# A recommender tower on one core: VectorE's sums of a slice as two of 64 columns instead of four of 32

## The chip, the cores and the metric

The program runs on one core of one Trainium2 chip. The metric is the device time of one execution in microseconds (us), taken as the median of several runs; one more execution was profiled. The core has a matrix engine (TensorE, PE in the profile; its weight loads are PEld), three engines for elementwise work (VectorE or DVE, ScalarE or ACT, GpSimd or POOL) and SyncE (SP), which here only issues transfers. Each engine works through its own list of instructions in order, and they meet at semaphores. TensorE writes into PSUM, which is divided into banks of 512 fp32 columns.

## The reference, cut to what matters

For 1024 samples, 39 embeddings of 16 numbers are gathered and go through three layers that multiply fields pairwise; the layers' results, summed over the 16 dimensions, feed a small network of three matrix products.

```python
def _cin_layer(X0, Xi, W, b):
    H = W.shape[0]
    F0_, Fi = (X0.shape[1], Xi.shape[1])
    Wr = W.reshape(H, F0_, Fi)
    return jnp.einsum('hjk,bjd,bkd->bhd', Wr, X0, Xi) + b[None, :, None]
...
for W, b in Ws:
    Xi = _cin_layer(X0, Xi, W, b)
    res.append(Xi.sum(axis=2))
...
h = jnp.maximum(h @ W_top1 + b_top1, 0.0)
h = jnp.maximum(h @ W_top2 + b_top2, 0.0)
y = h @ W_top3
```

The change touches the second of the three layers: for each sample b and dimension d, the 128 outputs h are the sum over the 39 fields j of x0[b, j, d] times a matrix product y_j[b, h].

## The kernel before

The samples are worked in eight chunks of 128 (c = 0 to 7). A chunk of the second layer has sixteen **slices**, one per dimension (d = 0 to 15), with the samples on the partitions. In a slice TensorE makes the 39 products y_j as ten **groups** (g = 0 to 9) of four fields each, the last of three. A group is three matmuls of 512 columns (L1046 to L1048: high by high, high by low and low by high part, since fp32 is split in two), and it goes into one of four PSUM banks, the `ring`. Group g of the whole sequence takes the bank of the group four before it, so TensorE waits, ahead of L1046, until that group has been read: for `act_group` where ScalarE read it, for `dve_unit` where VectorE did.

```python
e, b = (d, g - RING) if g >= RING else (d - 1, g - RING + GROUPS)
if b in ACT_GROUPS[e]:
    after(pe, act_group, scaled(c, e, b))
else:
    after(pe, dve_unit, summed(c, e, DVE_BEFORE[e][b + 1]))
```

ScalarE reads groups 0, 2, 4, 5, 7 and 9 and writes each field, multiplied by x0, as a term of its own into `terms` (L665). VectorE reads groups 1, 3, 6 and 8, and adds its sixteen fields up into two further terms (L852 and L856 begin them, L860 goes on). So a slice leaves 23 + 2 = 25 terms of 128 columns; `terms` is kept twice, for even and odd slices. Group 0 of a slice thus takes the bank of VectorE's group 6 of the slice before, group 2 that of its group 8, group 5 that of group 1, and group 7 that of group 3.

The 25 terms of a slice are summed by VectorE during the next slice, `sum_terms` (L803 to L819), by TENSOR_REDUCE at L815 over the terms for a stretch of columns. The table `SUM_AFTER` (L52) says behind which of VectorE's groups which part stands, and `SUM_PARTS` (L53) into how many parts the 128 columns are cut. The first part waits for ScalarE's and VectorE's terms of the slice before; the last part counts up `x2_done`. For that count ScalarE and VectorE wait ahead of the next slice but one, since their copy of `terms` must be free, and SyncE waits for it ahead of writing four slices to memory (`x2_write`, L348). Behind that write SyncE's queue has the loads of the next pair tiles.

Other work stands on TensorE between the groups, at places written out by hand in tables (`G_AT`, `Z2_PLACES`, `X0T_AT`, `L0_AT`): matmuls of the first layer for the next half chunk (L944 to L946, behind groups 3 and 5 of a slice, behind 7 and 9 in slice 0 and 6 and 8 in slice 8, and none in slices 7 and 15), and from chunk 1 on the third layer and the network of the chunk before (L957, L976, L985, L1023) and transposes (L1007). VectorE also makes the low half of a split (L766) and sums of the first layer (L777) at two places each in a chunk. All orders are fixed in the program; there is no scheduler.

Of the kernel before, what the change touches and what calls it, by code (L numbers as in the profile page):

```python
# [9 lines left out]
def build_tower(nc, dense_ctx, ids, tables, W_top1, b_top1, W_top2, b_top2, W_top3, W0, b0, W1, b1, W2, b2, out):  # L10
# [38 lines left out]

    TERMS = [ACT_BEFORE[d][GROUPS] + 2 for d in range(D)]  # L50

    SUM_AFTER = {1: (0,), 3: (1, 2), 6: (3,)}  # L52
    SUM_PARTS = 4  # L53
    SUM_WIDTH = H // SUM_PARTS

    def scaled(c, d, g):
# [72 lines left out]
    with ctx:  # L129
# [583 lines left out]
        def _(dve):  # L713
# [47 lines left out]
            def step(c, odd, layer1, following, previous, mlp, gathers):  # L761
# [41 lines left out]
                def sum_terms(e, part):  # L803

                    d = e % D
                    if part == 0:
                        after(dve, act_group, scaled(c, e, GROUPS - 1))
                        after(dve, dve_unit, summed(c, e, DVE_BEFORE[d][GROUPS]))
                        if d % (D // QUARTERS) == 0:
                            q = d // (D // QUARTERS)  # L810
                            chunk = c if e >= 0 else c - 1
                            after(dve, x2_out[q % 2], 32 * chunk + 16 * (q // 2))
                    h = slice(SUM_WIDTH * part, SUM_WIDTH * (part + 1))
                    a = slice(h.start // 2, h.stop // 2)
                    last = nc.vector.tensor_reduce(  # L815
                        twos(x2_s[:, d % X2_SLOTS, h]),
                        terms[:, d % 2, a, 0:TERMS[d], :].rearrange("p a t b -> p a b t"), AX.X, ALU.add)
                    if part == SUM_PARTS - 1:
                        last.then_inc(x2_done, 1)  # L819
# [11 lines left out]
                for d in range(D):  # L831
# [8 lines left out]
                    for g in range(GROUPS):  # L840
# [23 lines left out]
                        if d or previous:  # L864
                            for part in SUM_AFTER.get(g, ()):
                                sum_terms(d - 1, part)
                if previous and not layer1:
                    for part in range(SUM_PARTS):
                        sum_terms(-1, part)
# [280 lines left out]
```

## Time and profile before

| what | us |
|---|---|
| median of three runs (1358.30 to 1364.53) | 1363.24 |
| the profiled execution | 1361.18 |
| its span, first to last instruction | 1359.4 |
| TensorE busy | 1270.5 |
| VectorE busy | 1086.4 |
| ScalarE busy | 1038.6 |
| GpSimd busy | 885.6 |

The span is one execution; some 1.8 us lie around it. Busy time is the union of an engine's instructions, and TensorE's includes overlapped, modelled ends of matmuls, so 93% does not tell whether it waited. The wait lists and the timelines tell that. In a timeline consecutive instructions of the same kind are merged into one line, with the start of the first, the time from there to the end of the last, and the count.

### The profile page before, as it was taken

Reading aid. Unit: us, or ns where it says so; the run is one execution under the profiler, and the core shown is the slowest. Engines: PE = TensorE matmul, PEld = TensorE weight load, DVE = VectorE, ACT = ScalarE, POOL = GpSimd, SP = SyncE. Lnnn points to the kernel's source line nnn. Section 1 sums busy time; section 2 is a strip of 40 time slices with the busy share of each in tenths; the row PEclk is TensorE's granted clock in tenths of the full one; section 3 lists DMA queues with packets and bytes.
Section 4 is the critical chain, followed back from the end, with each engine's and each line's share of the span. In section 5 each row is a group of like instructions: output and inputs, shape, how many; then the busy total and the mean of one; then the engine's idle time right before and its main releaser. Section 6 shows DMA issues by size and latency. Waiting matters only on the chain.

```text
span 1359.4 us, 23231 instructions
## 1 busy us (share of the span) xinstructions
PE 1270.5 (93%) x6037; PEld 1043.7 (77%) x6037; DVE 1086.4 (80%) x2693; ACT 1038.6 (76%) x3353; POOL 885.6 (65%) x655
## 2 busy tenths in 40 slices
PE   2269999999999999999999999999999999999998
PEld 2247777788878788788877788787887888788876
DVE  3058999878888888878888888978788788888992
ACT  2228988788778878788778887888778887788772
POOL 6677777887678777787668867687668644463000
PEclk9669999999999999999999999999999999999998
DMA  6243223421224223322124223322224212231000
GB/s 225 40 116 74 64 64 77 93 72 43 58 68 95 53 68 73 89 55 65 48 73 94 62 53 76 81 57 61 60 66 103 65 44 57 69 81 26 16 17 16
DMA packets 71022, 92.39 MB, mean 68 GB/s; under 512 B 31681, under 2 KB 53698, under 8 KB 69602
## 3 DMA queue, kind: packets, MB, share of 16 engines
q1 hardware_dynamic: 60742, 87.75, 25.1%
q0 software_dynamic: 9984, 2.58, 2.3%
q8 instruction: 53, 0.87, 0.3%
q14 instruction: 87, 0.71, 0.2%
q10 hardware_dynamic: 156, 0.48, 0.1%
HBM read 21.03 MB, written 10.95 MB: 24 GB/s over the span
## 4 chain that ended last, share of the span: by engine, by line
PE 84%; DVE 6%; POOL 3%; issue 3%; ACT 2%; DMA 1%; SPq 0%; ACTq 0%; DVEq 0%; POOLq 0%
PE ring L1046 20%; PE ring L1048 19%; PE ring L1047 19%; PE side L1023 5%; PE side L957 4%; PE l_ps L944 4%; PE l_ps L946 4%; PE l_ps L945 4%; POOL e_in L438 3%; DVE x_s L815 3%; DVE terms L860 2%; PE side L976 2%; PE side L1007 1%; PE side L985 1%; PE side L1097 1%
## 5 line engine op out<-in xcount | busy, mean ns | idle before, releaser
L665 ACT ACTIVATE terms<-ring,e_both 128x128 f32<-128x128 f32 x2944 | 836.9, 399 | 215.2 <-PE ring L1048 210.5
L1046 PE MATMUL ring<-w_hi,x_hi 128*128 128x512 f32 (+1 forms) x1280 | 555.3, 434 | 8.5 <-DVE terms L860 5.0
L860 DVE SCALAR_TENSOR_TENSOR terms<-ring,e_both,terms 128x128 f32<-128x128 f32 x1792 | 508.7, 345 | 57.1 <-PE ring L1048 55.0
L1048 PE MATMUL ring<-w_hi,x_lo 128*128 128x512 f32 (+1 forms) x1280 | 498.9, 390 | 0.0
L1047 PE MATMUL ring<-w_lo,x_hi 128*128 128x512 f32 (+1 forms) x1280 | 497.2, 388 | 0.0
L815 DVE TENSOR_REDUCE x_s<-terms 128x32 f32<-128x800 f32 x512 | 489.8, 978 | 0.8 <-ACT terms L665 0.7
L481 POOL TENSOR_TENSOR pairs_lo<-pairs,pairs_hi 117x1024 fp32r<-117x1024 f32 (+1 forms) x104 | 250.0, 2404 | 229.2 <-ACT pairs_hi L582 228.9
L438 POOL DMA_INDIRECT e_in<-in_tbl,idx x312 | 305.2, 978 | 84.9 <-issue 75.8
L1046 PEld LDWEIGHTS ring<-w_hi,x_hi 128*128 128x128 f32 x1280 | 242.7, 190 | 64.5 <-DVE terms L860 14.1
L1048 PEld LDWEIGHTS ring<-w_hi,x_lo 128*128 128x128 f32 x1280 | 241.1, 188 | 50.6
L1047 PEld LDWEIGHTS ring<-w_lo,x_hi 128*128 128x128 f32 x1280 | 243.4, 190 | 40.1
L470 POOL TENSOR_TENSOR pairs<-x_rep,pairs 117x1024 f32<-117x1024 f32 (+1 forms) x104 | 250.0, 2404 | 10.5 <-DMA pairs<-x_t 9.8
L852 DVE SCALAR_TENSOR_TENSOR terms<-ring,e_both,b_rows 128x128 f32<-128x128 f32 x128 | 44.9, 351 | 116.9 <-PE ring L1048 116.9
L582 ACT ACTIVATE pairs_hi<-pairs 117x1024 fp32r<-117x1024 f32 (+1 forms) x109 | 119.6, 1097 | 23.9 <-DVE pairs L794 23.9
L944 PE MATMUL l_ps<-pairs_hi,v_hi 117*128 117x512 f32 (+1 forms) x224 | 94.9, 424 | 32.2 <-DVE pairs_lo L799 20.3
L957 PEld LDWEIGHTS side<-g_t,w_t 128*128 128x128 f32 x546 | 100.3, 188 | 22.2
L957 PE MATMUL side<-g_t,w_t 128*128 128x128 f32 x546 | 102.2, 273 | 0.0
L492 POOL TENSOR_TENSOR blocks<-xb,own 128x312 f32<-128x312 f32 x112 | 79.3, 730 | 25.5 <-PE side L1023 23.6
L946 PE MATMUL l_ps<-pairs_lo,v_hi 117*128 117x512 f32 (+1 forms) x224 | 90.5, 404 | 0.0
L945 PE MATMUL l_ps<-pairs_hi,v_lo 117*128 117x512 f32 (+1 forms) x224 | 90.4, 404 | 0.0
L944 PEld LDWEIGHTS l_ps<-pairs_hi,v_hi 117*128 117x128 f32 (+1 forms) x224 | 43.2, 193 | 48.3 <-DVE pairs_lo L799 23.5
L1023 PE MATMUL side<-blocks,x_r 128*128 128x320 f32 x224 | 79.0, 434 | 0.0
(111 smaller groups left out, 656.2 us busy)
## 6 DMA issues: line engine op xcount, KB each, us to landing
pairs<-x_t SPq DMA_DIRECT2D x312, 156.0 KB
x_scratch<-x_s SPq DMA_DIRECT2D x32, 256.0 KB, 2.2
x_r<-x_scratch SPq DMA_DIRECT2D x7, 1024.0 KB, 5.9
x_rep<-x_t SPq DMA_DIRECT2D x45, 156.0 KB
g_t<-in_L_rec_W SPq DMA_DIRECT2D x2, 2496.0 KB, 9.9
e_in<-in_tbl,idx POOLq DMA_INDIRECT x312
x_scratch<-e_both SPq DMA_DIRECT2D x8, 312.0 KB, 8.1
xb<-x_scratch SPq DMA_DIRECT2D x8, 312.0 KB
```

The costliest lines, as they stand in the source:

```text
L438: nc.gpsimd.indirect_dma_start(e_in[:, f, :], None, tables[f], bass.IndirectOffsetOnAxis(ap=idx[:, f:f + 1], axis=0)).then_inc(gathered, 16)
L470: nc.gpsimd.tensor_tensor(products[0:rows, :], x0_rep[0:rows, :], products[0:rows, :], ALU.mult).then_inc(pair_made, 1)
L481: nc.gpsimd.tensor_tensor(pairs_lo[0:rows, i % 2, :], pair_slot(chunk, i)[0][0:rows, :], pairs_hi[0:rows, i % 2, :].bitcast(f32), ALU.subt ...
L665: last = nc.scalar.activation(term(d, ACT_BEFORE[d][g] + i), twos(ring[:, (GROUPS * d + g) % RING, i * H:(i + 1) * H]), ACT.Copy, scale=sc ...
L815: last = nc.vector.tensor_reduce(twos(x2_s[:, d % X2_SLOTS, h]), terms[:, d % 2, a, 0:TERMS[d], :].rearrange("p a t b -> p a b t"), AX.X, ...
L860: nc.vector.scalar_tensor_tensor(out=acc, in0=y, scalar=scale_of(j, d), in1=acc, op0=ALU.mult, op1=ALU.add).then_inc(dve_unit, 1)
L944: nc.tensor.matmul(acc, v_hi[0:rows, t, :], p_hi, start=(t == 0), stop=False)
L957: last = nc.tensor.matmul(side[:, 0, 0:P], w2_t[:, j * H:(j + 1) * H], g_t[:, j, :], start=(j == 0), stop=(j == FIELDS - 1))
L1023: nc.tensor.matmul(side[:, r % 2, 0:SAMPLES_PER_G * GCOLS], x2_r[:, r, :], blocks[:, r % BLOCK_SLOTS, :, :].rearrange("p b j -> p (b j)"), ...
L1046: nc.tensor.matmul(acc, x1_hi[:, x], w1_hi[:, w], start=True, stop=False)
L1047: nc.tensor.matmul(acc, x1_hi[:, x], w1_lo[:, w], start=False, stop=False)
L1048: nc.tensor.matmul(acc, x1_lo[:, x], w1_hi[:, w], start=False, stop=True).then_inc(y_group, 1)
```

## The change

The table and the number of parts change; nothing else does.

```diff
-    SUM_AFTER = {1: (0,), 3: (1, 2), 6: (3,)}
-    SUM_PARTS = 4
+    SUM_AFTER = {3: (0,), 6: (1,)}
+    SUM_PARTS = 2
     SUM_WIDTH = H // SUM_PARTS
```

On VectorE, in the first slice that has sums in it (slice 1 of chunk 0), the order before is as follows. L852, L856 and the two L860 behind them are group 1, each further four L860 are groups 3, 6 and 8, and L815 are the sums.

```order
L852 SCALAR_TENSOR_TENSOR terms<-ring,e_both,b_rows 128x64x2
L856 TENSOR_SCALAR terms<-ring,e_both 128x64x2
L860 SCALAR_TENSOR_TENSOR terms<-ring,e_both,terms 128x64x2 x2
L815 TENSOR_REDUCE x_s<-terms 128x32
L860 SCALAR_TENSOR_TENSOR terms<-ring,e_both,terms 128x64x2 x4
L815 TENSOR_REDUCE x_s<-terms 128x32 x2
L860 SCALAR_TENSOR_TENSOR terms<-ring,e_both,terms 128x64x2 x4
L815 TENSOR_REDUCE x_s<-terms 128x32
L860 SCALAR_TENSOR_TENSOR terms<-ring,e_both,terms 128x64x2 x4
```

And this is the same place on VectorE after the change:

```order
L852 SCALAR_TENSOR_TENSOR terms<-ring,e_both,b_rows 128x64x2
L856 TENSOR_SCALAR terms<-ring,e_both 128x64x2
L860 SCALAR_TENSOR_TENSOR terms<-ring,e_both,terms 128x64x2 x6
L815 TENSOR_REDUCE x_s<-terms 128x64
L860 SCALAR_TENSOR_TENSOR terms<-ring,e_both,terms 128x64x2 x4
L815 TENSOR_REDUCE x_s<-terms 128x64
L860 SCALAR_TENSOR_TENSOR terms<-ring,e_both,terms 128x64x2 x4
```

Groups 1 and 3 now stand together, the first half of the columns is summed behind group 3, and the second half between groups 6 and 8, where a quarter was.

At the end of the program VectorE has the sums of the last slice in one go. Before:

```order
L860 SCALAR_TENSOR_TENSOR terms<-ring,e_both,terms 128x64x2 x4
L815 TENSOR_REDUCE x_s<-terms 128x32 x2
L860 SCALAR_TENSOR_TENSOR terms<-ring,e_both,terms 128x64x2 x4
L815 TENSOR_REDUCE x_s<-terms 128x32
L860 SCALAR_TENSOR_TENSOR terms<-ring,e_both,terms 128x64x2 x4
L815 TENSOR_REDUCE x_s<-terms 128x32 x4
L878 TENSOR_TENSOR blocks<-xb,own 128x312 x16
```

There VectorE has this after the change:

```order
L860 SCALAR_TENSOR_TENSOR terms<-ring,e_both,terms 128x64x2 x6
L815 TENSOR_REDUCE x_s<-terms 128x64
L860 SCALAR_TENSOR_TENSOR terms<-ring,e_both,terms 128x64x2 x4
L815 TENSOR_REDUCE x_s<-terms 128x64
L860 SCALAR_TENSOR_TENSOR terms<-ring,e_both,terms 128x64x2 x4
L815 TENSOR_REDUCE x_s<-terms 128x64 x2
L878 TENSOR_TENSOR blocks<-xb,own 128x312 x16
```

Two sums stand where four did, at the same point. On TensorE and ScalarE every instruction stands where it stood.

## Rows read from the trace of the kernel before

**Rows 1.** The head of the page: span; busy us, share, instructions per engine.

```profile
span 1359.4 us, 23231 instructions
...
PE 1270.5 (93%) x6037; PEld 1043.7 (77%) x6037; DVE 1086.4 (80%) x2693; ACT 1038.6 (76%) x3353; POOL 885.6 (65%) x655
```

**Rows 2.** Who waited for whom: us in total, times, longest; SyncE's queue last.

```profile
DVE terms L852 <- PE ring L1048: 116.9, 102, 3.2
...
PEld ring L1046 <- DVE terms L860: 14.1, 34, 1.8
...
PE ring L1046 <- DVE terms L860: 5.0, 10, 1.4
...
SPq L338 <- POOL pairs_lo L481: 522.1, 66, 15.1
```

**Rows 3.** VectorE's groups by line: count, busy us, mean ns, idle before.

```profile
L860 DVE SCALAR_TENSOR_TENSOR terms<-ring,e_both,terms 128x128 f32<-128x128 f32 x1792 | 508.7, 345 | 57.1 <-PE ring L1048 55.0
L815 DVE TENSOR_REDUCE x_s<-terms 128x32 f32<-128x800 f32 x512 | 489.8, 978 | 0.8 <-ACT terms L665 0.7
...
L777 DVE TENSOR_REDUCE z<-l_ps 128x128 f32<-128x1024 f32 x8 | 9.8, 1222 | 0.0
```

**Rows 4.** VectorE's timeline, chunk 0, slice 10 (start us, us, instruction): groups 6, 8.

```profile
195.08 1.87 DVE L815 TENSOR_REDUCE x_s<-terms 128x32 f32<-128x800 f32 x2
196.94 1.13 DVE L860 SCALAR_TENSOR_TENSOR terms<-ring,e_both,terms 128x128 f32<-128x128 f32 x4
197.98 0.98 DVE L815 TENSOR_REDUCE x_s<-terms 128x32 f32<-128x800 f32 x1
198.88 1.12 DVE L860 SCALAR_TENSOR_TENSOR terms<-ring,e_both,terms 128x128 f32<-128x128 f32 x4
```

**Rows 5.** TensorE's timeline there: group 6's last matmul, next slice's group 2.

```profile
196.50 0.40 PE L1048 MATMUL ring<-w_hi,x_lo 128*128 128x512 f32 x1
...
200.05 0.49 PE L1046 MATMUL ring<-w_hi,x_hi 128*128 128x512 f32 x1
```

**Rows 6.** VectorE's timeline, chunk 4: slice 3 (groups 6, 8), group 8 of 13, 14.

```profile
745.33 1.13 DVE L860 SCALAR_TENSOR_TENSOR terms<-ring,e_both,terms 128x128 f32<-128x128 f32 x4 [1.11 <-PE ring L1048]
...
747.26 1.12 DVE L860 SCALAR_TENSOR_TENSOR terms<-ring,e_both,terms 128x128 f32<-128x128 f32 x4
...
844.96 1.18 DVE L860 SCALAR_TENSOR_TENSOR terms<-ring,e_both,terms 128x128 f32<-128x128 f32 x4
...
853.92 1.12 DVE L860 SCALAR_TENSOR_TENSOR terms<-ring,e_both,terms 128x128 f32<-128x128 f32 x4
```

**Rows 7.** TensorE's timeline there: group 2 of slices 4, 14 and 15.

```profile
749.18 0.64 PE L1046 MATMUL ring<-w_hi,x_hi 128*128 128x512 f32 x1
...
846.83 0.40 PE L1046 MATMUL ring<-w_hi,x_hi 128*128 128x512 f32 x1
...
855.10 0.50 PE L1046 MATMUL ring<-w_hi,x_hi 128*128 128x512 f32 x1
```

**Rows 8.** VectorE's timeline, chunk 7, slice 11: sums behind group 3, then group 8.

```profile
1282.02 1.87 DVE L815 TENSOR_REDUCE x_s<-terms 128x32 f32<-128x800 f32 x2
...
1285.74 1.12 DVE L860 SCALAR_TENSOR_TENSOR terms<-ring,e_both,terms 128x128 f32<-128x128 f32 x4
```

**Rows 9.** TensorE's timeline there: slice 11's group 2, group 3's end, slice 12's group 2.

```profile
1278.92 0.48 PE L1046 MATMUL ring<-w_hi,x_hi 128*128 128x512 f32 x1
...
1280.39 0.39 PE L1048 MATMUL ring<-w_hi,x_lo 128*128 128x512 f32 x1
...
1287.06 0.48 PE L1046 MATMUL ring<-w_hi,x_hi 128*128 128x512 f32 x1
```

**Rows 10.** VectorE's timeline, chunk 0, slice 7: group 6.

```profile
171.16 1.12 DVE L860 SCALAR_TENSOR_TENSOR terms<-ring,e_both,terms 128x128 f32<-128x128 f32 x4
```

**Rows 11.** TensorE's timeline there: group 0 of slice 8, idle time in brackets.

```profile
172.42 0.47 PE L1046 MATMUL ring<-w_hi,x_hi 128*128 128x512 f32 x1 [0.71 <-DVE terms L860]
```

**Rows 12.** ScalarE's timeline, chunk 0: groups 7 and 9 of slice 10, group 0 of 11.

```profile
197.81 3.01 ACT L665 ACTIVATE terms<-ring,e_both 128x128 f32<-128x128 f32 x11
```

## The prediction

> **What bounds the kernel now.** I read the head of the page first: TensorE is busy 93% of 1359.4 us, VectorE 80% [rows 1]. A busy TensorE can still be waiting inside that share, so the second view is the list of who waited for whom. There TensorE and its weight loads lost 5.0 and 14.1 us to VectorE's products of ring groups in 1360 us, while VectorE waited 116.9 us for TensorE ahead of its group 1 alone [rows 2]. So TensorE sets the end nearly everywhere, and VectorE has time to spare on average. Ahead of the 512 sums VectorE idled 0.8 us in all [rows 3]. What matters is therefore not VectorE's total but whether each of its four groups of a slice is finished when TensorE wants the bank back: group g of a slice may start only when group g - 4 has been read. I went through the timelines of both engines slice by slice for the **room** of group 2, which needs the bank of the previous slice's group 8: the time from the end of VectorE's group 8 to the recorded start of TensorE's group 2.
>
> The tightest kind is a slice of chunk 0 [rows 4, 5]. TensorE's last matmul of group 6 ends at 196.50 + 0.40 = 196.90; VectorE takes group 6 at 196.94, the sum at 197.98, group 8 at 198.88, and is done at 198.88 + 1.12 = 200.00; TensorE starts group 2 at 200.05. The room is 0.05 us, the least that I see anywhere, and this group's first matmul takes 0.49 us where its neighbour takes 0.40: the slot is exactly used up, with 0.1 us already lost. VectorE could not have started earlier: group 6 had just arrived.
>
> **What the change removes.** The sum behind group 1 goes. Nobody waited for it; VectorE reaches group 3 0.90 us earlier (the next instruction after a sum starts 198.88 - 197.98 = 0.90 us behind it) and then waits for TensorE. That gives nothing where group 6 is met on time. Two instructions of four fall away per slice; what that saves on VectorE (below, 0.03 us per pair) lies in its waiting.
>
> **What it adds.** Behind group 3 one sum of 64 columns stands for two of 32, about the same time. Behind group 6 one of 64 stands for one of 32, between VectorE's groups 6 and 8. The trace has no sum of 1600 elements. Rows that bound it: two sums of 32 back to back take 1.87 us [rows 4], that is 0.90 more than one, as if nothing were saved; if all of a 128-element product's 0.345 us [rows 3] were fixed cost and paid once, it would take 2 x 0.978 - 0.345 = 1.61, that is 0.63 more. The nearest row is the other TENSOR_REDUCE, 1024 elements in 1.222 us [rows 3]: (1.222 - 0.978) / 224 = 1.09 ns per element, so 800 more elements cost **0.87 us**; I take that. A sum then starts 1.77 us before the next instruction and the saving on a pair is 2 x 0.90 - 1.77 = 0.03 us. (The Trainium skill, VectorE: DVE Perf Modes, section on the TRN2 errata, gives 58 cycles and one cycle an element at 0.96 GHz; by that estimate the step is 800 / 0.96 = 0.83 us and the total below falls by 1 us.)
>
> So the end of group 8 moves by 0.87 us in every slice where VectorE meets group 6 on time, and TensorE stalls by 0.87 minus the room. Where a stall is new, about 0.1 us is added for the late first matmul, as seen above. I read the room in the same way for all slices:
>
> - Chunk 0 has no work of a previous sample chunk beside it. Eleven of its slices have a room of 0.07 or less, like [rows 4, 5]: 11 x 0.87 = 9.6. Three have 0.52, 0.30 and 0.52: 0.35 + 0.57 + 0.35 + 0.3 = 1.6. Together **11.2**.
> - Chunks 1 to 6 carry extra matmuls on TensorE between groups 6 and 2, which make room. Two slices of each have none: slice 14 [rows 6, 7], where VectorE is done at 853.92 + 1.12 = 855.04 and group 2 starts at 855.10, and slice 7: 12 x 0.87 = 10.4. Slice 13 has 846.83 - (844.96 + 1.18) = 0.69 [rows 6, 7] (0.56 to 0.84 over the chunks), 0.2 each: 1.2. Slices 2, 3 and 6 have some 0.80, as 749.18 - (747.26 + 1.12) [rows 6, 7]; the ring group there follows a side matmul and its start is recorded 0.24 us before a full first matmul of its own (0.64 against 0.40), so I book nothing and keep 0.2 x 18 = 3.6 for the upper end. The others have more than 0.87. Together **11.6**.
> - Chunk 7 from slice 8 on: VectorE runs without a break from 1282.02 to 1286.86 and is late itself [rows 8, 9], so an earlier group 6 gives part back. The new loop from group 2 to group 2: 1278.92 to the end of group 3 at 1280.39 + 0.39 is 1.86; then 0.05 + 1.03 + 1.77 + 1.03 + 1.77 + 1.12 + 0.06 = 6.83; in all 8.69 against 1287.06 - 1278.92 = 8.14 [rows 9]. With the late matmul about 0.6, five times, and 0.9 and 0.4 in slices 8 and 5: **4.3**.
> - Given back: slices 7 and 15 have no layer-0 matmuls, and where chunk 0 meets them, and at the end, VectorE is behind for a whole slice. In [rows 10, 11] it holds group 6 from 171.16 to 172.28, and TensorE's group 0 waits for that until 172.42 (0.71 us of idle time, some 0.9 us late). With no sum behind group 1, group 6 comes 0.9 earlier and this wait goes; three such places: **-2.7**.
>
> Sum: 11.2 + 11.6 + 4.3 - 2.7 = 24.4. The end of the program sums the last slice in one go, by four sums before and two now; at 0.03 us per pair that is nothing. **+24 us** on the profiled execution of 1361.18 gives 1385. The median is 1363.24, 2 us above it, so I forecast 1387.
>
> **Moved waits.** Of the moved first sum: it waits for ScalarE's last group of the slice before, later than now, so less. The last sum also lets ScalarE begin the next slice and lets SyncE write four slices out. Behind that write SyncE queues the loads of the next pair tiles, which GpSimd waits for; but SyncE then waits 522.1 us for GpSimd's lower halves [rows 2], so 0.87 us more hides there. Uncovered, four writes in each of eight chunks would cost 32 x 0.87 = 28 us. For ScalarE see the third rival. TensorE and ScalarE keep their order.
>
> **The rivals.**
> 1. *Absorbed, 1363 us.* The four banks and the sum that leaves group 1 could make up the 0.87: that decides where VectorE reaches group 6 late, since it would reach it 0.9 earlier. [rows 8] and [rows 10] are such places. Against it: in [rows 4, 5] VectorE was free at 195.08 + 2 x 0.90 = 196.88 and group 6 arrived at 196.90, and in the first of [rows 6] it waited 1.11 us for TensorE ahead of group 6. It cannot start before the data is there.
> 2. *Faster by fewer instructions, about 1355 us.* If VectorE's throughput set the end, 2 x 0.03 x 128 = 8 us would go. For it: 80% busy, and [rows 10]. Against: the 116.9 us of waiting [rows 2]. The Trainium skill, Perfetto Trace Analysis, section Optimizing Scalar/DVE Operations, has both sides: grouping pays if the engine is saturated; where it is not saturated but makes bubbles elsewhere, breaking instructions up may let work finish sooner. By its 60 ns per instruction the gain would be 256 x 0.06 = 15 us, 1348; the waits in [rows 2] put this kernel on the second side.
> 3. *More than forecast, about 1394 us.* ScalarE may begin a slice only after the last sum of the slice before. Now that sum ends at 197.98 + 0.98 = 198.96 and ScalarE's group 0 starts at about 197.81 + 7 / 11 of 3.01 = 199.7 [rows 12]; the longer sum ends at 199.83. So some 0.1 to 0.3 us of ScalarE is lost in tight slices; if all of it reached TensorE, 25 x 0.27 = 7 us more. Against it: the bank of group 0 is wanted by group 4, some 1.5 us after it is read.
>
> **How the numbers follow.** Forecast 0.80, with its own ends: the step at 0.63 gives 7.5 + 7.9 + 1.5 - 2.7 = 14, and at 0.90 with the rooms of 0.80 lost and nothing given back 11.6 + 12.4 + 3.6 + 4.5 = 32, so 1377 to 1395. Absorbed 0.07, faster 0.03, ScalarE 0.10, which lies inside that. The runs of before spread over 6 us, so I put one more us at each end: 1376 to 1396. A measurement here can tell about 0.5% (7 us) from no change: slower by more than that 0.90, within 0.07, faster 0.03.
>
> **What would show it.** The sum of 64 columns at 1.85 us (1.61 to 1.87). The wait of TensorE and its weight loads on VectorE's L860 rising from 19 us to some 40, nearly all at group 2, and VectorE's own wait for TensorE growing, since it waits longer ahead of groups 1 and 3. Chunk 0 longer by about 8 to 10 us, each of chunks 1 to 6 by about 2. In chunk 0 one slice's group 2 should come 0.06 us after VectorE's group 8 and 0.87 later than now. I am wrong if group 2 shows rooms above zero there, if the sum takes under 1.6 us, or if stalls stand at groups 0 and 4 (then it is ScalarE).

## The result and the profile after

The changed kernel takes 1385.46 us in the median of eight runs (1381.42 to 1386.74), the kernel before 1362.31 us in eight runs beside it: ratio 1.0169, interval 1.0151 to 1.0188, so 23 us slower. The profiled execution took 1383.82 us with a span of 1382.0.

The head of the page of the changed kernel answers to [rows 1] (busy us, share of the span, instructions):

```profile
span 1382.0 us, 22975 instructions
PE 1277.0 (92%) x6037; PEld 1043.9 (76%) x6037; DVE 1078.0 (78%) x2437; ACT 1044.1 (76%) x3353; POOL 885.9 (64%) x655
```

VectorE has 256 instructions fewer and 8 us less to do, and the program is 23 us longer. The list of waits of the changed kernel answers to [rows 2] (who waited for whom: us in total, times, longest):

```profile
DVE terms L860 <- PE ring L1048: 155.6, 209, 1.6
...
DVE terms L852 <- PE ring L1048: 46.9, 68, 2.0
PEld ring L1046 <- DVE terms L860: 40.9, 62, 1.8
...
PE ring L1046 <- DVE terms L860: 20.8, 35, 1.5
...
ACT terms L665 <- DVE x_s L815: 0.4, 1, 0.4
...
SPq L338 <- POOL pairs_lo L481: 529.3, 66, 15.5
```

TensorE and its weight loads now lose 20.8 and 40.9 us to VectorE's ring groups where they lost 5.0 and 14.1 (the two overlap; they are not to be added up as lost time). ScalarE stands in the list with one wait for a sum, of 0.4 us; shorter waits are taken up further below. SyncE's cover of some 520 us is as it was.

VectorE's groups by line answer to [rows 3] (count, busy us, mean ns, idle before):

```profile
L815 DVE TENSOR_REDUCE x_s<-terms 128x64 f32<-128x1600 f32 x256 | 463.3, 1810 | 0.3
```

The sum of 1600 elements takes 1.810 us, 0.832 more than one of 800. The timelines of the place of [rows 4, 5], chunk 0, slice 10 to 11, are first VectorE's and then TensorE's (start us, us, instruction, idle time before it in brackets):

```profile
200.64 1.13 DVE L860 SCALAR_TENSOR_TENSOR terms<-ring,e_both,terms 128x128 f32<-128x128 f32 x4 [0.64 <-PE ring L1048]
201.68 1.81 DVE L815 TENSOR_REDUCE x_s<-terms 128x64 f32<-128x1600 f32 x1
203.41 1.12 DVE L860 SCALAR_TENSOR_TENSOR terms<-ring,e_both,terms 128x128 f32<-128x128 f32 x4
```

```profile
200.21 0.39 PE L1048 MATMUL ring<-w_hi,x_lo 128*128 128x512 f32 x1
...
204.58 0.50 PE L1046 MATMUL ring<-w_hi,x_hi 128*128 128x512 f32 x1 [0.68 <-DVE terms L860]
```

VectorE idles 0.64 us ahead of group 6, takes it 0.04 us after TensorE's last matmul of it ends (200.60), and is done with group 8 at 203.41 + 1.12 = 204.53. TensorE takes group 2 at 204.58. From the end of group 6 to the start of group 2 it was 200.05 - 196.90 = 3.15 us and is now 3.98: 0.83 more, the whole step. At the place of the last lines of [rows 6, 7], in chunk 4, which had no room in the kernel before either, the two engines read:

```profile
868.60 1.81 DVE L815 TENSOR_REDUCE x_s<-terms 128x64 f32<-128x1600 f32 x1
870.33 1.12 DVE L860 SCALAR_TENSOR_TENSOR terms<-ring,e_both,terms 128x128 f32<-128x128 f32 x4
```

```profile
871.50 0.50 PE L1046 MATMUL ring<-w_hi,x_hi 128*128 128x512 f32 x1 [0.75 <-DVE terms L860]
```

Again 0.05 us from VectorE's end (871.45) to TensorE's start. I took the length of every slice, from one group 0 to the next, from the two timelines. What VectorE does late in one slice shows in the length of the next, since the next slice's group 2 waits for it. The differences, summed:

| stretch | forecast us | measured us |
|---|---|---|
| chunk 0 from slice 1, with the slice 0 behind it | 9.4 | 7.7 |
| chunks 1 to 6, slices 1 to 15 | 11.6 | 10.8 |
| slices 0 of chunks 2 to 7 | 0 | 1.8 |
| chunk 7 from slice 1 | 3.4 | 3.0 |

The whole of the third line is one slice, chunk 3's slice 0, 1.82 us longer (below). The four lines make 23.3 us. The last slice of all, which has no group 0 behind it, is 0.8 us longer, and what stands ahead of slice 1 and behind the last ring group is 1.5 us shorter; so the two profiled spans differ by 22.6.

### The profile page after: what moved, and what is told of

It is laid out like the page before. It is cut to its first block, busy times and chain, and to the rows that moved or that the text cites. A ratio compares the mean times of both kernels' runs of the same rounds, so it can differ in the third digit from the quotient of the medians.

```text
span 1382.0 us, 22975 instructions
## 1 busy us (share of the span) xinstructions
PE 1277.0 (92%) x6037; PEld 1043.9 (76%) x6037; DVE 1078.0 (78%) x2437; ACT 1044.1 (76%) x3353; POOL 885.9 (64%) x655
## 4 chain that ended last, share of the span: by engine, by line
PE 74%; DVE 15%; issue 4%; POOL 3%; ACT 2%; DMA 1%; DVEq 0%; ACTq 0%; POOLq 0%
PE ring L1046 17%; PE ring L1048 16%; PE ring L1047 16%; DVE terms L860 7%; DVE x_s L815 6%; PE l_ps L944 4%; PE side L957 4%; PE l_ps L946 4%; PE l_ps L945 4%; PE side L1023 4%; POOL e_in L438 3%; PE side L976 2%; PE side L1007 1%; PE side L985 1%; ACT terms L665 1%
## 5 line engine op out<-in xcount | busy, mean ns | idle before, releaser
L860 DVE SCALAR_TENSOR_TENSOR terms<-ring,e_both,terms 128x128 f32<-128x128 f32 x1792 | 507.4, 345 | 156.5 <-PE ring L1048 155.6
L1046 PE MATMUL ring<-w_hi,x_hi 128*128 128x512 f32 (+1 forms) x1280 | 556.2, 435 | 24.5 <-DVE terms L860 20.8
L815 DVE TENSOR_REDUCE x_s<-terms 128x64 f32<-128x1600 f32 x256 | 463.3, 1810 | 0.3
L1046 PEld LDWEIGHTS ring<-w_hi,x_hi 128*128 128x128 f32 x1280 | 242.9, 190 | 89.1 <-DVE terms L860 40.9
L470 POOL TENSOR_TENSOR pairs<-x_rep,pairs 117x1024 f32<-117x1024 f32 (+1 forms) x104 | 249.9, 2403 | 10.3 <-DMA pairs<-x_t 9.7
L944 PE MATMUL l_ps<-pairs_hi,v_hi 117*128 117x512 f32 (+1 forms) x224 | 94.9, 424 | 32.7 <-DVE pairs_lo L799 20.7
L852 DVE SCALAR_TENSOR_TENSOR terms<-ring,e_both,b_rows 128x128 f32<-128x128 f32 x128 | 44.7, 349 | 50.8 <-PE ring L1048 46.9
L944 PEld LDWEIGHTS l_ps<-pairs_hi,v_hi 117*128 117x128 f32 (+1 forms) x224 | 43.4, 194 | 48.8 <-DVE pairs_lo L799 23.9
## 6 DMA issues: line engine op xcount, KB each, us to landing
g_t<-in_L_rec_W SPq DMA_DIRECT2D x2, 2496.0 KB, 10.3
```

What stands on the lines that cost most here:

```text
L470: nc.gpsimd.tensor_tensor(products[0:rows, :], x0_rep[0:rows, :], products[0:rows, :], ALU.mult).then_inc(pair_made, 1)
L815: last = nc.vector.tensor_reduce(twos(x2_s[:, d % X2_SLOTS, h]), terms[:, d % 2, a, 0:TERMS[d], :].rearrange("p a t b -> p a b t"), AX.X, ...
L860: nc.vector.scalar_tensor_tensor(out=acc, in0=y, scalar=scale_of(j, d), in1=acc, op0=ALU.mult, op1=ALU.add).then_inc(dve_unit, 1)
L944: nc.tensor.matmul(acc, v_hi[0:rows, t, :], p_hi, start=(t == 0), stop=False)
L1046: nc.tensor.matmul(acc, x1_hi[:, x], w1_hi[:, w], start=True, stop=False)
```

## The experiments

The diffs are against the kernel before. Where they show pairs in `SUM_AFTER`, these are first column and width in place of part numbers; `sum_terms` takes them, and its changed lines are left out. The medians of the kernel before were 1361.97 us beside the first four, 1360.71 beside the next three and 1359.89 beside the last two.

### Same two places, four instructions

```diff
-    SUM_AFTER = {1: (0,), 3: (1, 2), 6: (3,)}
+    SUM_AFTER = {3: ((0, 32), (32, 32)), 6: ((64, 32), (96, 32))}
```

> Four sums of 32 columns as before, but at the two places of the changed kernel: two behind group 3, two behind group 6. Theory (the time between VectorE's groups 6 and 8 is what TensorE pays): the second sum behind group 6 adds 0.90 us there (two in a row take 1.87, one 0.98) where the sum of 64 columns adds 1810 - 978 = 0.83, so about as slow as the changed kernel and a little slower: 1386 to 1390 us. Rival (the long instruction itself is what costs, because TensorE or ScalarE waits for one instruction of 1.81 us): no long instruction is left, so about 1362 us. Second rival (the count of instructions sets VectorE's pace): about as before, 1362.

Measured 1388.74 us, ratio 1.0203 (1.0183 to 1.0222). With no long instruction left the loss is all there, and a little larger. So the place is what costs; by the medians the merging itself is worth about 3 us in this place (against 1385.46). The intervals of the two ratios just overlap, but the slices of the two traces differ the same way: most slices without room are 0.05 to 0.12 us longer here, as two sums of 32 in a row take 1.87 us [rows 4] and one of 64 takes 1.81.

### Same places as before, only the pair merged

```diff
-    SUM_AFTER = {1: (0,), 3: (1, 2), 6: (3,)}
+    SUM_AFTER = {1: ((0, 32),), 3: ((32, 64),), 6: ((96, 32),)}
```

> The places of before with 32, 64 and 32 columns behind groups 1, 3 and 6: only the two sums that stood together behind group 3 become one. Theory: what stands between groups 6 and 8 is as before, so no change, 1360 to 1363 us; the sum behind group 3 is 0.06 us shorter and can at most give 1 us. Rival (fewer instructions pay because VectorE is near its limit): 0.06 x 128 = 8 us less, 1354. Second rival (a long instruction costs in itself): 128 long ones, half of those in the changed kernel, some 10 us more, 1373.

Measured 1360.63 us, ratio 0.9992 (0.9982 to 1.0001): no change. One instruction fewer per slice is worth a microsecond or nothing (by the interval 2.4 us at most), and 128 long sums cost nothing where TensorE does not wait behind them.

### The first quarter stays behind group 1

```diff
-    SUM_AFTER = {1: (0,), 3: (1, 2), 6: (3,)}
+    SUM_AFTER = {1: ((0, 32),), 3: ((32, 32),), 6: ((64, 64),)}
```

> 32, 32 and 64 columns behind groups 1, 3 and 6: the last sum is that of the changed kernel, but the first quarter stays behind group 1. The prediction says that taking the sum away from group 1 gives nothing but 2.7 us where VectorE is late, so this kernel costs 0.83 us in the same slices: 1385 to 1390 us. Rival: VectorE is late at group 6 in more slices than that, because of the 64 columns behind group 3; with 32 there it has 0.83 us more in hand ahead of group 6, and slices 7, 8 and all of the last chunk pay less: 1373 to 1379. ScalarE's rival (it waits for the last sum): same last sum at the same place, as slow as the changed kernel, 1385.

Measured 1375.90 us, ratio 1.0104 (1.0085 to 1.0124): 9.6 us less than the changed kernel, with the same sum at the same last place. The expectation that I drew from my prediction is wrong. The rival's range of 1373 to 1379 was met, but only in small part for its reason: slices 7 and 8 cost as much as in the changed kernel. Chunk 0 and slices 8, 14 and 15 of chunks 1 to 6 are as long as there to 0.1 us, so the step behind group 6 is paid in full; and as ScalarE's rival would act in just such slices, this total does not decide on it. The list of waits shows where most of the difference lies. First the changed kernel, then this one:

```profile
PE l_ps L944 <- DVE z_part L777: 11.4, 7, 1.9
```

```profile
PE l_ps L944 <- DVE z_part L777: 5.3, 7, 1.0
```

In slice 0 of chunks 1 to 7 VectorE makes a sum of the first layer (L777, `z_part`), and it stands in its queue behind the sums that follow group 3. TensorE's next first-layer matmuls (L944) overwrite what L777 reads and wait for it. 32 columns fewer behind group 3 bring that 0.88 us forward, in seven slices. Slices 10 to 13 of the last chunk also lose nothing here, where the changed kernel loses 0.5 us in each, and a fall of TensorE's clock in the changed kernel's trace (below) is missing here. So the 14 us of this kernel are not the price of its last sum alone: slices 1 to 15 lose 19 us against the kernel before, and slices 0 win 5 back. The kernel before has this wait as well, with the same 11.4 us; the change to it did not touch it, since one sum of 64 there lasts as long as two of 32.

### Three quarters behind group 6

```diff
-    SUM_AFTER = {1: (0,), 3: (1, 2), 6: (3,)}
+    SUM_AFTER = {3: ((0, 32),), 6: ((32, 96),)}
```

> 32 columns behind group 3 and 96 behind group 6: the time between groups 6 and 8 grows by another 0.83 us, to 1.67 over before. Theory: every slice pays 1.67 minus its room. By the rooms of chunk 4 (1.2, 1.4, 0.8, 0.8, 0.95, 1.6, 0.8, 0, 2.1, 1.4, 1.0, 1.0, 1.0, 0.7, 0, 1.6 us) that is about 10 us a chunk, in chunk 0 about 18 and in the last about 9: 80 us in all, 1430 to 1455 us, not twice 23. Rival (a fixed cost of each long instruction): about as the changed kernel, 1375 to 1390.

Measured 1448.00 us, ratio 1.0634 (1.0611 to 1.0658), 86 us more: twice the step costs nearly four times as much, since now almost every slice's room is used up. Chunks 1 to 6 lost 8.4 to 10.3 us each, chunk 0 16.3 and the last chunk 7.7; the rest lies behind them. The prediction's rule, step minus room, holds at the double dose: in chunk 4 it gives slices 1 to 15 to 0.16 us each, but for slice 8, which lost 1.18 us where the rule gives 1.67. Slices 0 of chunks 2 to 7 are 0.5 to 0.9 us shorter than before, as only 32 columns stand behind group 3.

### Three quarters behind group 3

```diff
-    SUM_AFTER = {1: (0,), 3: (1, 2), 6: (3,)}
+    SUM_AFTER = {3: ((0, 96),), 6: ((96, 32),)}
```

> 96 columns behind group 3 and 32 behind group 6, none behind group 1: the time between groups 6 and 8 is that of before, and the quarter of group 1 goes behind group 3, which then has 0.98 + 1.67 = 2.65 us instead of 1.87. Prediction (only the time between groups 6 and 8 is paid, the sum behind group 1 is free to move): 1360 to 1364 us. Theory after the first four runs (what stands behind group 3 is paid too, in slice 0, where TensorE's first-layer matmuls wait for a sum that VectorE makes behind it, 11.4 us in the kernel before, and in the last chunk): 0.8 us in seven slices 0, 0.5 to 0.8 in some six slices of the last chunk, 10 us in all or a little more, 1370 to 1378.

Measured 1383.49 us, ratio 1.0153 (1.0129 to 1.0178): the reading that only the time between groups 6 and 8 is paid, which gave no change, is wrong. It has the sign of the second theory, but 23 us where that gave 10 to 17. The wait for L777 grew:

```profile
PE l_ps L944 <- DVE z_part L777: 17.5, 7, 2.8
```

That is 6.1 us more. Most of the rest is in the same slices and is not waiting. TensorE's timeline of this kernel in slice 0 of chunk 4 (start us, us, instruction):

```profile
726.90 0.49 PE L944 MATMUL l_ps<-pairs_hi,v_hi 117*128 117x512 f32 x1 [2.56 <-DVE z_part L777]
727.23 0.40 PE L945 MATMUL l_ps<-pairs_hi,v_lo 117*128 117x512 f32 x1
...
729.44 0.63 PE L944 MATMUL l_ps<-pairs_hi,v_hi 117*128 117x512 f32 x1
729.87 0.63 PE L945 MATMUL l_ps<-pairs_hi,v_lo 117*128 117x512 f32 x1
```

And the table by stretches (us, busy us per engine with counts, then granted clock, DMA share and GB/s) of this kernel there:

```profile
721.50:728.20 6.70, 4.03 (x17) 2.70 (x16) 6.70 (x13) 4.38 (x14) 3.09 (x4) 1.00 0.08 12
728.29:731.71 3.42, 3.42 (x11) 2.83 (x10) 1.42 (x5) 0.90 (x3) 3.42 (x2) 0.50 0.31 84
731.71:738.40 6.69, 6.69 (x32) 5.47 (x31) 5.27 (x12) 6.07 (x20) 4.37 (x5) 1.00 0.79 227
```

After an idle time of 2.56 us TensorE starts again at the full clock, and 1.4 us later the granted clock stands at 0.50 for 3.42 us: 1.2 GHz instead of 2.4. The matmuls follow each other at 0.43 us instead of 0.23, so about half of such a stretch, 1.6 us, is lost. The clock falls at six of the seven such stalls, for 3.4 or 6.8 us. The lengths of slices 0 and 1 of chunks 1 to 6 grew by 17.5 us in all, some 5 of it by longer waiting and some 12 in the 27 us at the low clock; in chunk 7, where the clock did not fall, they grew by 0.74.

### The first-layer sum ahead, the sums as before

```diff
-                        if layer1 and (d, g) == Z0_AT[half]:
+                        if layer1 and half and (d, g) == Z0_AT[half]:
                             z0_half(half)
...
+                        if layer1 and (d, g) == (0, 3):
+                            z0_half(0)
                         if d or previous:
                             for part in SUM_AFTER.get(g, ()):
```

> The kernel before with one step moved: in slice 0 the first-layer sum of the first half stands between group 3 and the sums behind it, instead of behind those sums. The theory from the runs so far: TensorE waited 11.4 us in seven places for it, 1.7 us each, and gets it 1.79 us earlier: 7 to 11 us less, 1351 to 1356 us. Rival (slice 0 is short because of VectorE's total work there, and another wait takes its place at once): no change, 1360 to 1363.

Measured 1351.65 us, ratio 0.9941 (0.9921 to 0.9961): 9 us faster than the kernel before. The wait for L777 is gone from TensorE's list. Slices 0 are 1.5 to 1.8 us shorter, and the slices behind them 0.55 longer, since group 8 of slice 0 is now the last to come: its room fell from 1.2 to 0.05 us.

### The same, with 48, 48 and 32 columns

```diff
-    SUM_AFTER = {1: (0,), 3: (1, 2), 6: (3,)}
+    SUM_AFTER = {1: ((0, 48),), 3: ((48, 48),), 6: ((96, 32),)}
```

The moved first-layer sum is in this kernel too.

> The same step and the sums as 48, 48 and 32 columns behind groups 1, 3 and 6: a shorter stay behind group 3, a longer one behind group 1, where nobody waits, and the 32 columns between groups 6 and 8 that before has. If the places add up: the 7 to 11 us of the moved step and 2 to 3 more from the last chunk, 1348 to 1353 us. Rival (three sums instead of four save VectorE 0.06 us a slice and no more): as the moved step alone.

Measured 1350.82 us, ratio 0.9920 (0.9902 to 0.9937). It is faster than the kernel before and the changed one; from the kernel with the moved step alone it can't be told apart (0.8 us).

### Three quarters behind group 3, the first-layer sum ahead

```diff
-    SUM_AFTER = {1: (0,), 3: (1, 2), 6: (3,)}
+    SUM_AFTER = {3: ((0, 96),), 6: ((96, 32),)}
```

The moved first-layer sum is in this kernel too.

> 96 columns behind group 3, 32 behind group 6, and the first-layer sum of slice 0 moved ahead of the 96 columns. The first kernel of this kind lost 22.8 us, of which its trace puts some 17 in slices 0 and 1 of chunks 1 to 6: TensorE idles 2.6 to 2.8 us for that first-layer sum, and behind six of the seven stalls the granted clock is 0.50 for 3.4 to 6.8 us. Theory: without the stall both go, and of the rest about 7 us stay (0.48 in slice 8 of seven chunks, 3 in the last chunk): 1358 to 1368 us. Rival (VectorE is simply late by 0.87 us in slice 0, whatever its order): still 1375 or more, with the clock falling.

Measured 1366.20 us, ratio 1.0045 (1.0031 to 1.0060), 17 us less than without the moved step. From 103 us on, 3 us behind the start of chunk 0, the granted clock stays at 1.0 through all eight chunks. So the stall for L777 and the fall of the clock that went with it were the cause of those 17 us; the one was not taken away without the other. (The stalls in that trace were 2.32 to 2.78 us, not 2.6 to 2.8.) The 6 us that stay lie in slices 8 (0.5 us each) and the last chunk, where VectorE reaches group 6 later with 96 columns behind group 3.

### The changed kernel, the first-layer sum ahead

```diff
-    SUM_AFTER = {1: (0,), 3: (1, 2), 6: (3,)}
-    SUM_PARTS = 4
+    SUM_AFTER = {3: (0,), 6: (1,)}
+    SUM_PARTS = 2
```

The moved first-layer sum is in this kernel too.

> The changed kernel with the same first-layer sum moved ahead. Theory of the room: TensorE gets the sum 1.73 us earlier in seven slices 0, but the room of group 2 behind those slices is only 0.55 us in the changed kernel (1.2 before), so about 0.5 us a chunk stays, and the one fall of the clock in chunk 3 goes: 3 to 5 us less than the changed kernel, 1379 to 1383 us. Rival (the two costs lie in different places and add up, as in the kernel before, which won 9 us by this step): 1374 to 1377.

Measured 1381.57 us, ratio 1.0146 (1.0126 to 1.0166). That is 3.9 us below the changed kernel's median, where the kernel before won 9 by the same step; but the intervals of the two ratios overlap, so the runs alone do not tell this kernel from the changed one. In the two traces its slices are 4.2 us shorter, of which some 1.5 are the fall of the clock, which it does not have. Slices 0 are 1.1 to 1.8 us shorter than in the kernel before, and the slices behind them 1.3 us longer instead of 0.55: the longer sum behind group 6 takes most of it back through group 8.

## Why the prediction was right or wrong

**What bounds the kernel** held. TensorE sets the end, and VectorE's 8 us of saved work show nowhere: rival 2 (faster by fewer instructions) is out, by the result and by the kernel in which only the pair is merged.

**The step between groups 6 and 8** is the right mechanism: the end of group 6 to the start of group 2 grew by 0.83 us at [rows 4, 5], the same place without a long instruction loses as much, and the double dose costs what step minus room gives. Of TensorE's 20.8 us of waiting for VectorE, 18.7 stand at group 2. The size was taken as 0.87 us from the other reduction, and is 0.832 (a sum of 96 columns takes 2.642 us, another 0.832 more); this alone is some 1 us of the sum. By the one cycle an element at 0.96 GHz of the Trainium skill, VectorE: DVE Perf Modes, section on the TRN2 errata, the step was an estimated 800 / 0.96 = 0.83 us. The measured step agrees with it better than with my slope from L777, which reads PSUM while L815 reads `terms` in SBUF. That this is why the slope was off is not shown.

**Chunk 0** was mis-sized, 9.4 against 7.7 us, just outside the 8 to 10 named as a sign. I booked the full step in eleven slices and took 0.9 us back at two places of the chunk. The trace has the full step (0.82 to 0.84) in seven slices of it and 0.62 in the slice 0 behind, and in slices 7, 9 and 15 the length fell by 0.10 to 0.12: where VectorE was behind, the removed sum behind group 1 pays back all of the step, in three places and not two. There rival 1 (absorbed) is right. Slices 5, 6 and 10, with some room, lost 0.49, 0.70 and 0.45, together 1.64 against 1.6.

**Chunks 1 to 6** held: slices 8 and 15 lost 0.70 and 0.83 (forecast 0.87 each), slice 14 0.15 to 0.25 (0.2). The slices with a room of 0.80 to 1.09 lost 0.05 at most, so the upper end that I kept for them was not needed. **Chunk 7** lost 0.5 us in slices 10 to 13 where I had 0.6, and 0.73 and 0.38 in slices 8 and 5 where I had 0.9 and 0.4.

**Moved waits.** SyncE's cover held. Of rival 3, ScalarE's wait is there and its price is not. In the slice shown above the longer sum ends at 201.68 + 1.81 = 203.49, and ScalarE's group 0 starts 0.04 us later, 0.45 us behind its instruction before where 0.25 is usual:

```profile
203.53 1.16 ACT L665 ACTIVATE terms<-ring,e_both 128x128 f32<-128x128 f32 x4
```

Some fourteen slices start so, 0.04 us behind the sum. The list of waits has only one of them, as it leaves out idle times of less than 0.15 us. But TensorE never idles ahead of group 4, which takes the bank of group 0, and it waits for ScalarE's other groups no longer than before (1.0 us in all), so nothing of it reached TensorE.

**The sign that I named for VectorE** missed in part: its waiting ahead of group 1 did not grow but fell from 116.9 to 46.9 us, because group 8 ends later and group 1 is there already; ahead of the other groups it rose from 55.0 to 155.6 us. TensorE's waiting for VectorE rose to 61.7 us by the two rows and not to some 40, as the new stalls stand in both.

**What I had not seen** is the wait of L944 for L777. It is in the list of waits of the kernel before (11.4 us in seven places, the longest 1.7), and I went past it because the change leaves it as it is. In the changed kernel it is 11.4 us again, but at one place it is 1.90 us (1.62 before) and the granted clock falls behind it:

```profile
569.58 0.49 PE L944 MATMUL l_ps<-pairs_hi,v_hi 117*128 117x512 f32 x1 [1.90 <-DVE z_part L777]
```

```profile
563.00:570.00 7.00, 5.10 (x25) 3.92 (x24) 5.41 (x12) 5.52 (x18) 5.92 (x6) 1.00 0.32 74
570.02:573.43 3.41, 3.41 (x11) 2.85 (x10) 3.21 (x7) 0.28 (x2) 3.41 (x2) 0.50 0.12 35
573.43:580.00 6.57, 6.57 (x30) 5.37 (x29) 3.98 (x9) 5.62 (x20) 3.87 (x5) 1.00 0.73 223
```

That is the 1.8 us of chunk 3's slice 0: 0.3 of longer waiting and some 1.5 of clock, in the one execution that was profiled. So a step 0.04 us too large and a give-back counted once too few made the forecast of 24.4 too high, and a fall of the clock that I had not in the sum made up part of it; without it the four lines of the table would make 21.8 instead of 23.3. That the total came within 1 us is in part luck. The mechanism is not: the loss stands in the slices and at the group where it was booked.

## What to carry to other kernels

An engine with a fifth of its time free can still set the pace at a single hand-over: read, for each buffer that is handed back, the time from its release to its next use, and charge an inserted instruction with its length minus that room, slice by slice. Merging instructions paid nothing here, where the engine has idle time; what counted was what stands between receiving a buffer and giving it back. Long work belongs behind a hand-over for which nobody waits; whether anybody does has to be read for every buffer, as the 96 columns behind group 3 showed. A list of waits is worth reading to its end even for lines that the change leaves alone: here taking away the 11.4 us on one of them won 9 us, and merging two sums in their place 1 us or nothing.

## What the runs showed of the hardware

I had not expected that a single stall of TensorE changes the clock of what follows. In the changed kernel the granted clock went to 0.50 for 3.4 us, from 0.4 us after TensorE had started again, behind the stall of 1.90 us in chunk 3. Behind one as long in chunk 5 it stayed at 1.0:

```profile
888.26 0.49 PE L944 MATMUL l_ps<-pairs_hi,v_hi 117*128 117x512 f32 x1 [1.91 <-DVE z_part L777]
```

With three quarters behind group 3 it fell at six of seven stalls of 2.32 to 2.78 us, for 3.4 us or, at the two longest, 6.8 us, and the fall began anywhere from 0.7 us ahead of TensorE's start to 1.5 us behind it. At 0.50 the matmuls of 512 columns followed at 0.43 instead of 0.23 us. At the seven stalls of up to 1.72 us in the kernel before it stayed at 1.0. So the length of the stall alone does not decide, and what else does no run here tells.
